# A graph-transformer kernel on one core: initial loads divided by partitions, and the edge lists loaded behind the first round of x

## The chip, the cores and the metric

The kernel runs on one core of one Trainium2 chip. The metric is the time of one execution on the device, in microseconds (us). The kernel before was timed in three runs; one further execution was recorded by the hardware profiler, and all rows below come from that one.

## The reference

The input is `x`, 3125 nodes of 256 features, and a list of 53125 edges (`src`, `dst`), sorted by `dst`; it holds 25000 random edges in both directions and a loop at each node.

```
xn  = layernorm(x)
x   = x + gnn(xn) + mix(xn)
out = x + ffn(layernorm(x))

gnn: h = silu(xn @ W_in.T + b_in); term = out = h
     for i in 1..6: term = segment_sum(term[src], dst) / degree / i; out += term
     result out @ W_out.T + b_out
mix: linear attention with 8 heads (k and v normalised per head), gelu, two products
ffn: two of eight experts, chosen from the mean of all nodes; layernorm
```

## The kernel before, in words

The 3125 nodes are cut into 25 tiles of 125 nodes, one node per partition; five tiles are a round, so there are five rounds. `x1` holds x as 125 partitions of 25 tiles of 256 words.

*Start (L347 to L358).* SyncE issues, in this order, the constants `cst`, the five rounds of x (one load each, 125 partitions, 640 KB, semaphore `x_in[r]`), and the two edge lists `dst` and `src`. Each list lies in SBUF as 128 rows of 536 words that overlap: row p starts at edge 416 p. Rows 0 to 126 (FULLP = 127) are one load (L354) and the last, shorter row of 293 words is another (L357). Then follow the constants `grp` (L358), a wait for `code_ready`, the write of the windows to DRAM (L362), and twelve weights (L378). ScalarE's own queue loads `w_kv` and `b_kv` (L541, L542), `w_in`, and three bias rows spread over 125 partitions (L547, semaphore `token_in`); the last of these is what GpSimd's L461 waits for.

*Vector engine (L757 to L898).* VectorE centres `w_kv` (L771 to L773), takes the statistics of x round 0 (L780) when `x_in[0]` has come, and waits for `token_in` before it normalises five tiles (L795). It then waits for both edge lists and packs them into `code` (L897). After that comes the first token round, in which tiles 0 to 3 each are followed by the statistics of one more round of x (L860, L778), each with a wait on `x_in[r]`.

*Token round (L849, L564, L464, L308).* For each tile TensorE turns the next tile (L1289), multiplies by `w_in` (L1318) and by `w_kv` (L1323). VectorE adds the bias (L854, `h_biased`) and copies keys and values (L864); ScalarE applies silu and squares (L575, L579); GpSimd adds the residual and copies the turned tile (L470 to L475). TensorE may start tile n only when VectorE has added the bias of tile n - 1, as both share one PSUM bank.

*Graph tables.* `windows` is a DRAM copy of `code` in overlapping windows of 128 edges. In rounds 1 and 2 VectorE compares the groups of nodes with samples of `dst` (L814) and so finds the first window of each group; after L912 GpSimd gathers one window per group (L483). From them come counts of edges between tiles of nodes, as fp8 matrices.

*Copy of h (L382, L383).* When all 25 tiles of `acc` hold silu's result, SyncE writes `acc`, 125 partitions, 3.2 MB, to DRAM (`term_dram`). The copy is read only if a count can't be held in fp8. VectorE waits for it at L1002, ahead of the one-hots (L938) of tile 2.

*Rest.* Six diffusion steps (L1413, then L1502, the long stretch of the kernel), with the count matrices reloaded from DRAM by SyncE, the mixer's products beside the first steps, then the two experts (L1597, L1615) and the output.

Of the kernel before, what the change touches and what calls it, by code (L numbers as in the profile page):

```python
# [33 lines left out]
N, D, E = 3125, 256, 53125  # L34
P = 125
T = N // P
R = 5
ROUNDS = T // R
# [14 lines left out]
EC = 416  # L53
ECH = EC + W - AL
NS = EC // AL
PAD = 4095
FULLP = (E - ECH) // EC + 1
# [5 lines left out]
SAMPLES = (5, 5, 5, 5, 6)  # L63
assert 2 * sum(SAMPLES) == NS
REST = G - 512
N_WEIGHTS = 12
MAGIC = 12582912.0
Y_SCALE = 2.0 ** 11
# [31 lines left out]
def gps_kernel(nc, a, out):  # L100

    ctx = ExitStack()
    with ctx:
        def sb(name, shape, dt=F32):
            return ctx.enter_context(nc.sbuf_tensor(name, shape, dt))
# [4 lines left out]
        def sem(name):  # L110
            return ctx.enter_context(nc.semaphore(name))
# [9 lines left out]
        x1 = sb("x1", [P, T, D])  # L121
        acc = sb("acc", [P, T, D])
# [147 lines left out]
        def banks(b, n=1):  # L270

            return ps[:, b:b + n, :].rearrange("p b c -> p (b c)")
# [29 lines left out]
        S = names  # L302
# [3 lines left out]
        x_in = [sem(f"x_in{r}") for r in range(ROUNDS)]  # L306
# [5 lines left out]
        x_v, out_v, term_v = rounds_view(a["x"]), rounds_view(out), rounds_view(term_dram)  # L312
# [30 lines left out]
        def _(sp):  # L343
# [1 line left out]
                sp.sem_inc(slot_out[j], 16)  # L345
                sp.sem_inc(out_in[j], 16)
            sp.dma_start(cst[:, :], a["const"][:, 0:C_GRP]).then_inc(S["cst_in"], 16)  # L347
            for r in range(ROUNDS):
                sp.dma_start(x1[:, R * r:R * r + R, :], x_v[:, R * r:R * r + R, :]).then_inc(x_in[r], 16)  # L349

            sp.wait_ge(S["pad_set"], 2)
            for lst, name in ((di, "dst"), (si, "src")):
                src = a[name]
                sp.dma_start(lst[0:FULLP, :], bass.AP(src.tensor, 0, [[EC, FULLP], [1, ECH]])).then_inc(S["edges_in"], 16)  # L354
                for p in range(FULLP, 128):
                    n = E - EC * p
                    sp.dma_start(lst[p:p + 1, 0:n], bass.AP(src.tensor, EC * p, [[n, 1], [1, n]])).then_inc(S["edges_in"], 16)  # L357
            sp.dma_start(grp, a["const"][:, C_GRP:C_NODE]).then_inc(S["const_in"], 16)  # L358

            sp.wait_ge(S["code_ready"], 1)  # L360
# [5 lines left out]
            for dst, src in ((wq_t[:, :, :], a["w_q_t"].rearrange("(k p) f -> p k f", p=128)),  # L366
# [12 lines left out]
                loads += 1  # L379
            assert loads == N_WEIGHTS  # L380

            sp.wait_ge(S["silu_done"], 2 + T)  # L382
            sp.dma_start(term_v, acc[:, :, :]).then_inc(S["h_kept"], 16)  # L383

            with sp.Fori(0, ROUNDS) as i:
                for j in range(R):
# [25 lines left out]
            with sp.If(bad == 1):  # L412
                sp.dma_start(src_all, a["src"].rearrange("(p e) -> p e", p=P)).then_inc(S["gen_init"], 16)
                sp.dma_start(dst_all, a["dst"].rearrange("(p e) -> p e", p=P)).then_inc(S["gen_init"], 16)
                sp.dma_start(node_row, a["const"][0:P, C_NODE:C_END]).then_inc(S["gen_init"], 16)
                sp.wait_ge(S["h_kept"], 16)
                sp.dma_start(acc[:, :, :], term_v).then_inc(S["gen_init"], 16)
                with sp.Fori(0, STEPS) as k:
                    sp.wait_ge(S["gen_step"], k + 1)
                    sp.dma_start(term_v, sums[:, :, 0:D]).then_inc(S["gen_stored"], 16)  # L420
                sp.wait_ge(S["gen_stored"], 16 * STEPS)
# [20 lines left out]
                                 fin[:, j, :]).then_inc(out_in[j], 16)  # L442
            for j in range(R):
                sp.wait_ge(out_in[j], 16 + 16 * ROUNDS)
            sp.wait_ge(S["h_kept"], 16)


        @block.gpsimd
# [90 lines left out]
        def _(act):  # L539
# [51 lines left out]
            for d in range(GD):  # L591
                act.wait_ge(S["row_done"], d + 1)
                act.activation(of_place[:, d, 0:512], banks(3 + d)[0:1, :], ACT.Copy).then_inc(S["row_kept"], 1)
            act.wait_ge(S["row_done"], GD + 1)
            act.activation(of_place[:, 0:GD - 1, 512:G], banks(0)[0:1, 0:REST * (GD - 1)].rearrange("p (d g) -> p d g", d=GD - 1),
                           ACT.Copy).then_inc(S["row_kept"], 1)
            act.activation(of_place[:, GD - 1, 512:G], banks(4)[0:1, 0:REST], ACT.Copy).then_inc(S["row_kept"], 1)

# [143 lines left out]
        def _(dve):  # L742
# [32 lines left out]


            def statistics(r):
                dve.wait_ge(x_in[r], 16)  # L778
                for j in range(R):
                    dve.bn_stats(st[:, R * r + j, :], x1[:, R * r + j, :]).then_inc(S["stats"], 1)  # L780

            def deviations(t0, t1, times):
# [4 lines left out]
                norm_back(link, s, lnu[:, t0:t1], mean[:, t0:t1], rstd[:, t0:t1])  # L787

            statistics(0)
            deviations(0, R, 1)  # L790
            dve.wait_ge(S["wkv_ready"], 1)


            def normalize(n, j):
                dve.tensor_scalar(xn[:, j, :], x1[:, bass.ds(n, 1), :].rearrange("p o f -> p (o f)"),  # L795
                                  mean[:, bass.ds(n, 1)], rstd[:, bass.ds(n, 1)],
                                  ALU.subtract, ALU.mult).then_inc(S["xn_ready"], 1)
# [94 lines left out]
            dve.wait_ge(S["token_in"], 16 * 4)  # L892
            for j in range(R):
                normalize(j, j)
            dve.wait_ge(S["edges_in"], 16 * 2 * (1 + 128 - FULLP))

            dve.scalar_tensor_tensor(code[:, :], si[:, :], 4096.0, di[:, :], ALU.mult, ALU.add).then_inc(S["code_ready"], 1)  # L897
            token_round(0, False, first=True)  # L898
# [48 lines left out]
            with dve.Fori(0, ROUNDS) as i:  # L947
                for j in range(R - 1):
                    n = R * i + j
# [34 lines left out]
            klink = Links(dve, S["dve_kv"], ROUNDS)  # L984
            dve.wait_ge(S["weights_in"], 16 * N_WEIGHTS)
            dve.wait_ge(S["kv_summed"], T)
# [12 lines left out]
                klink(dve.scalar_tensor_tensor(kvs[:, 0, :], kvs[:, 1, :], lncol[:, 1:2], kvs[:, 0, :], ALU.mult, ALU.add))  # L999
                dve.scalar_tensor_tensor(kv_bd[:, c, :], kvs[:, 0, :], 1.0 / N, mask, ALU.mult, ALU.mult).then_inc(S["kvbd_ready"], 1)  # L1000
            link(dve.memset(orr, 0))
            dve.wait_ge(S["h_kept"], 16)  # L1002
            for j in range(2, R):
                one_hots(j)
                first_step(j - 2, j - 2)
# [24 lines left out]
            with dve.Fori(0, ROUNDS) as i:  # L1030
                for j in range(R):
                    n = R * i + j
# [20 lines left out]
            with dve.If(bad == 1):  # L1053
# [5 lines left out]
                with dve.Fori(0, STEPS) as k:  # L1059
# [3 lines left out]
                    with dve.Fori(0, EP) as e:  # L1063
                        n = EP * k + e
# [209 lines left out]
        def _(pe):  # L1274
# [57 lines left out]
            def head_products(i):  # L1332

                for j in range(R):
                    pe.wait_ge(S["kvn_ready"], R * i + j + 1)
                    for c in range(KC):
                        add(banks(1)[:, 129 * c:129 * c + 129], kvn[:, j, c, 0:128], kvn[:, j, KC + c, :])
                    add(banks(2)[:, 0:KC * 129], ones[0:P, :],
                        kvn[:, j, KC:2 * KC, :].rearrange("p b f -> p (b f)")).then_inc(S["kv_summed"], 1)
# [37 lines left out]
            for d in range(GD - 1):  # L1377
                mm(banks(0)[0:1, REST * d:REST * d + REST], ones16[:, :], oh_l[:, d, 512:G], start=True, stop=True)
            mm(banks(4)[0:1, 0:REST], ones16[:, :], oh_l[:, GD - 1, 512:G], start=True, stop=True).then_inc(S["row_done"], 1)
            head_products(4)  # L1380
# [60 lines left out]
            pe.wait_ge(S["batch_out"], 4 + NB * T)  # L1441
            pe.wait_ge(S["weights_in"], 16 * N_WEIGHTS)
            for c in range(KC):
# [213 lines left out]
```

## Time and profile before

| | us |
|---|---|
| median of three runs | 1454.58 |
| lowest and highest | 1452.22, 1456.47 |
| the profiled execution's own time | 1458.0 |
| its span, first to last instruction | 1456.1 |
| TensorE busy | 1318.2 (91%) |
| VectorE busy | 661.4 (45%) |
| ScalarE busy | 436.1 (30%) |
| mean granted clock of TensorE | 0.957 |

In the rows PE is TensorE's matmul, PEld its weight load, DVE VectorE, ACT ScalarE, POOL GpSimd, and SPq the queue of SyncE, whose entries are issues of transfers; an issue's duration is not the transfer's. "DMA share" is the mean busy share of the core's 16 DMA engines. The granted clock is a share of 2.4 GHz, with 0.50 for 1.2 GHz. `region` and `big` are two large buffers with many uses: `di`, `si` and `code` all print as `region`, and so do `grp`, `xn` and the one-hots. The profiled execution's time lies 1.9 us above its span.

### The profile page before, as it was taken

To read this page: it belongs to the slowest core of one execution; us is meant where nothing else is said; L and a number is where in the kernel's file an instruction comes from. 1 tells how busy PE (TensorE), PEld (TensorE's weight loads), DVE (VectorE), ACT (ScalarE), POOL (GpSimd) and SP (SyncE) were. 2 spreads that over 40 slices of the span, in tenths; PEclk is the share of its full clock that TensorE was granted. 3 is DMA by queue.
4 is the path that set the end of the run, shared out by engine and by line. 5 is a ranking of instruction groups with operands and counts; after the bars stand their busy time and mean duration, and the time that the engine had idled before them with its cause. 6 is when DMAs were issued, how large, how long until landed. Compare 5 with 4: busy or idle time off the path is not lost.

```text
span 1456.1 us, 20833 instructions
## 1 busy us (share of the span) xinstructions
PE 1318.2 (91%) x6449; PEld 712.5 (49%) x6449; DVE 661.4 (45%) x1375; ACT 436.1 (30%) x813; POOL 118.7 (8%) x183
## 2 busy tenths in 40 slices
PE   3279867999999989999999999999999999838997
PEld 2135544555555565444444444444444555416775
DVE  2379686555555422222222222222222555557676
ACT  0133364444454421111111111111112222235644
POOL 2032531000000000000000000000000000004221
PEclk9689997999999999999999999999999999959999
DMA  4310021111111110222222222222222111020000
GB/s 131 115 48 1 9 79 33 34 41 36 33 35 42 34 55 31 72 74 76 75 71 74 77 73 72 74 77 74 72 74 74 59 60 61 0 65 19 18 25 28
DMA packets 42107, 80.18 MB, mean 55 GB/s; under 512 B 2350, under 2 KB 21971, under 8 KB 42074
## 3 DMA queue, kind: packets, MB, share of 16 engines
q1 hardware_dynamic: 40596, 78.01, 16.1%
q10 hardware_dynamic: 1078, 1.43, 0.3%
q0 software_dynamic: 400, 0.33, 0.1%
q8 instruction: 17, 0.28, 0.1%
q14 instruction: 16, 0.13, 0.0%
HBM read 59.95 MB, written 19.81 MB: 55 GB/s over the span
## 4 chain that ended last, share of the span: by engine, by line
PE 78%; DVE 7%; issue 5%; ACT 4%; SPq 3%; DMA 2%; POOL 1%; DVEq 0%; ACTq 0%; POOLq 0%
PE ps L1502 46%; PE ps L1397 10%; PE ps L1413 9%; PE ps L1615 4%; ACT big L719 2%; SPq L349 2%; PE ps L1483 2%; DMA region<-in_src 1%; PE ps L1547 1%; PE ps L1597 1%; PE ps L1464 1%; PE ps L1323 1%; PE ps L1284 1%; PE ps L1289 1%; ACT big L724 1%
## 5 line engine op out<-in xcount | busy, mean ns | idle before, releaser
L1502 PE MATMUL ps<-big,region 125*128 125x512 f16 x3125 | 678.4, 379 | 0.0
L1502 PEld LDWEIGHTS ps<-big,region 125*128 125x128 fp8e4 x3125 | 305.6, 98 | 363.5
L960 DVE SCALAR_TENSOR_TENSOR region<-ps,deg,region 125x256 f32<-125x256 f32 x125 | 60.3, 482 | 376.4 <-ACT region L611 376.4
L611 ACT ACTIVATE region<-ps,deg 125x256 f32<-125x256 f32 x150 | 70.9, 473 | 444.5 <-PE ps L1502 441.3
L1397 PE MATMUL ps<-region 128*128 128x125 f16 x625 | 170.7, 405 | 10.4 <-DVE deg L980 10.4
L1413 PE MATMUL ps<-big,region 125*128 125x512 f16 x625 | 167.8, 387 | 0.0
L627 ACT ACTIVATE region<-ps 125x375 fp8e4<-125x375 f32 x200 | 118.7, 594 | 148.5 <-PE ps L1397 147.3
L938 DVE TENSOR_TENSOR region<-region 128x3072 f16<-128x3072 f16 (+1 forms) x50 | 99.8, 1998 | 73.0 <-PE ps L1397 72.3
L1397 PEld LDWEIGHTS ps<-region 128*128 128x128 f16 x625 | 87.5, 140 | 67.2 <-DVE deg L980 10.5
L1413 PEld LDWEIGHTS ps<-big,region 125*128 125x128 fp8e4 x625 | 67.5, 108 | 68.5 <-issue 1.1
L526 POOL COPY acc<-region 125x256 f32 x25 | 10.0, 400 | 1043.1 <-ACT region L688 1043.1
L1597 PE MATMUL ps<-xt_all,big 128*128 (+1 forms) x480 | 71.4, 309 | 7.6 <-ACT big L719 5.7
L971 DVE TENSOR_TENSOR big<-region,big 125x256 f32 (+1 forms) x125 | 53.2, 425 | 54.7 <-ACT big L617 43.4
L617 ACT ACTIVATE big<-region 125x256 f32 (+1 forms) x125 | 51.6, 413 | 79.0 <-DVE region L960 79.0
L1615 PE MATMUL ps<-big 128*125 128x256 f16 x600 | 67.6, 273 | 4.6 <-ACT big L724 2.5
L964 DVE SCALAR_TENSOR_TENSOR acc<-region,coef,acc 125x256 f32 (+1 forms) x125 | 60.6, 484 | 20.0 <-DVE region L960 8.2
L1615 PEld LDWEIGHTS ps<-big 128*125 128x125 f16 x600 | 65.1, 137 | 6.8 <-ACT big L724 3.5
L1318 PE MATMUL ps<-w_in,region 128*125 128x256 f32 x100 | 29.5, 422 | 37.4 <-DVE big L854 37.4
L1597 PEld LDWEIGHTS ps<-xt_all,big 128*128 128x128 f16 x480 | 36.9, 101 | 40.6 <-ACT big L719 9.9
L1323 PE MATMUL ps<-w_kv,region 128*125 128x512 f32 x100 | 54.9, 678 | 0.0
L1289 PE MATMUL ps<-cst,region 125*128 125x125 f32 x150 | 31.3, 292 | 21.3 <-DVE region L795 13.0
L1214 DVE SCALAR_TENSOR_TENSOR big<-big,region 128x625 f16<-128x625 f32 x40 | 36.9, 922 | 28.1 <-ACT big L724 27.9
(241 smaller groups left out, 990.4 us busy)
## 6 DMA issues: line engine op xcount, KB each, us to landing
region<-counts SPq DMA_DIRECT2D x125, 390.6 KB
counts<-region SPq DMA_DIRECT2D x25, 390.6 KB
windows<-region SPq DMA_DIRECT2D x1, 3328.0 KB, 14.3
x<-in_x SPq DMA_DIRECT2D x5, 625.0 KB
term_dram<-acc SPq DMA_DIRECT2D x1, 3125.0 KB
out<-region SPq DMA_DIRECT2D x25, 125.0 KB
big<-in_e_w SPq DMA_DIRECT2D x4, 512.0 KB, 3.7
w_kv<-in_w_kv ACTq DMA_DIRECT2D x1, 512.0 KB, 3.7
```

The lines of the kernel that those rows point to most:

```text
L611: act.activation(lo_part[:, j, :], banks(j % 3)[0:P, D:2 * D], ACT.Copy, scale=deg[0:P, bass.ds(at, 1)]).then_inc(S["low_part"], 1)
L627: act.activation(to[:, :, GD * g:GD * (g + size)].rearrange("p c (s l) -> p s c l", l=GD), banks(4 + b % 4)[0:P, 0:size * P].rearrange("p ...
L938: dve.tensor_tensor(oh[h][:, :, :, 0:size], iota_g[:, :, 0:size].rearrange("p (o m) g -> p o m g", o=1).to_broadcast([128, 2, 128, size]), ...
L960: dve.scalar_tensor_tensor(u_sum[:, j, :], banks(j % 3)[0:P, 0:D], deg[0:P, bass.ds(at, 1)], lo_part[:, j, :], ALU.mult, ALU.add).then_inc ...
L964: dve.scalar_tensor_tensor(xa, u_sum[:, j, :], coef[0:P, bass.ds(k, 1)], xa, ALU.mult, ALU.add).then_inc(S["acc_done"], 1)
L971: dve.tensor_tensor(nxt[:, D:2 * D], u_sum[:, j, :], nxt[:, 0:D], ALU.subtract).then_inc(S["split_ready"], 1)
L1323: ins = mm(banks(6 + j % 2)[0:P, :], xt[:, j, c, :], w_kv[:, c, :], start=(c == 0), stop=(c == KC - 1))
L1397: ins = mm(banks(4 + b % 4)[:, P * s:P * s + P], oh[h][:, 1, :, g + s], oh[h][:, 0, 0:P, g + s], start=True, stop=True)
L1413: ins = mm(banks(j % 3)[:, :], stage[0:P, j, 128 * c:128 * c + 128].bitcast(F8), u[0][:, c, :], start=(c == 0), stop=(c == T - 1))
L1502: ins = mm(banks(j % 3)[:, :], stage[0:P, j, 128 * c:128 * c + 128].bitcast(F8), u[src][:, c, :], start=(c == 0), stop=(c == T - 1))
L1597: ins = mm(banks(b, 2)[:, col:col + size], w[:, e, c, to], y[:, c, bass.ds(R * P * i + col, size)], start=(k == 0), stop=(k == 3 * KC - 1))
L1615: ins = mm(banks(4 + j % 4)[0:P, 0:D], h[:, e, m, to], w[:, e, m, :], start=(k == 0), stop=(k == len(terms) - 1))
```

## The change

Each of the five loads of x becomes two, over partitions 0 to 119 and 120 to 124, on the same semaphore `x_in[r]`, which VectorE now awaits at 32. Each edge list is loaded in three parts, rows 0 to 111, 112 to 126 and the last row. The order on SyncE becomes `cst`, x round 0, the wait for `pad_set`, both lists, x rounds 1 to 4, `grp`. The copy of h is written in the same two parts as x. All waits on these semaphores are raised to match; the bytes and the computation stay the same.

```diff
--- before.py
+++ after.py
@@ -63,6 +63,9 @@
 SAMPLES = (5, 5, 5, 5, 6)
 assert 2 * sum(SAMPLES) == NS
 REST = G - 512
+TOKEN_PARTS = ((0, 120), (120, P))
+EDGE_PARTS = ((0, 112), (112, FULLP), (FULLP, 128))
+assert FULLP == 127
 N_WEIGHTS = 12
 MAGIC = 12582912.0
 Y_SCALE = 2.0 ** 11
@@ -345,16 +348,20 @@
                 sp.sem_inc(slot_out[j], 16)
                 sp.sem_inc(out_in[j], 16)
             sp.dma_start(cst[:, :], a["const"][:, 0:C_GRP]).then_inc(S["cst_in"], 16)
-            for r in range(ROUNDS):
-                sp.dma_start(x1[:, R * r:R * r + R, :], x_v[:, R * r:R * r + R, :]).then_inc(x_in[r], 16)
-
+
+            def x_load(r):
+                for p0, p1 in TOKEN_PARTS:
+                    sp.dma_start(x1[p0:p1, R * r:R * r + R, :], x_v[p0:p1, R * r:R * r + R, :]).then_inc(x_in[r], 16)
+
+            x_load(0)
             sp.wait_ge(S["pad_set"], 2)
             for lst, name in ((di, "dst"), (si, "src")):
                 src = a[name]
-                sp.dma_start(lst[0:FULLP, :], bass.AP(src.tensor, 0, [[EC, FULLP], [1, ECH]])).then_inc(S["edges_in"], 16)
-                for p in range(FULLP, 128):
-                    n = E - EC * p
-                    sp.dma_start(lst[p:p + 1, 0:n], bass.AP(src.tensor, EC * p, [[n, 1], [1, n]])).then_inc(S["edges_in"], 16)
+                for p0, p1 in EDGE_PARTS:
+                    n = ECH if p1 <= FULLP else E - EC * p0
+                    sp.dma_start(lst[p0:p1, 0:n], bass.AP(src.tensor, EC * p0, [[EC if p1 <= FULLP else n, p1 - p0], [1, n]])).then_inc(S["edges_in"], 16)
+            for r in range(1, ROUNDS):
+                x_load(r)
             sp.dma_start(grp, a["const"][:, C_GRP:C_NODE]).then_inc(S["const_in"], 16)
 
             sp.wait_ge(S["code_ready"], 1)
@@ -380,7 +387,8 @@
             assert loads == N_WEIGHTS
 
             sp.wait_ge(S["silu_done"], 2 + T)
-            sp.dma_start(term_v, acc[:, :, :]).then_inc(S["h_kept"], 16)
+            for p0, p1 in TOKEN_PARTS:
+                sp.dma_start(term_v[p0:p1], acc[p0:p1, :, :]).then_inc(S["h_kept"], 16)
 
             with sp.Fori(0, ROUNDS) as i:
                 for j in range(R):
@@ -413,7 +421,7 @@
                 sp.dma_start(src_all, a["src"].rearrange("(p e) -> p e", p=P)).then_inc(S["gen_init"], 16)
                 sp.dma_start(dst_all, a["dst"].rearrange("(p e) -> p e", p=P)).then_inc(S["gen_init"], 16)
                 sp.dma_start(node_row, a["const"][0:P, C_NODE:C_END]).then_inc(S["gen_init"], 16)
-                sp.wait_ge(S["h_kept"], 16)
+                sp.wait_ge(S["h_kept"], 16 * len(TOKEN_PARTS))
                 sp.dma_start(acc[:, :, :], term_v).then_inc(S["gen_init"], 16)
                 with sp.Fori(0, STEPS) as k:
                     sp.wait_ge(S["gen_step"], k + 1)
@@ -442,7 +450,7 @@
                                  fin[:, j, :]).then_inc(out_in[j], 16)
             for j in range(R):
                 sp.wait_ge(out_in[j], 16 + 16 * ROUNDS)
-            sp.wait_ge(S["h_kept"], 16)
+            sp.wait_ge(S["h_kept"], 16 * len(TOKEN_PARTS))
 
 
         @block.gpsimd
@@ -775,7 +783,7 @@
 
 
             def statistics(r):
-                dve.wait_ge(x_in[r], 16)
+                dve.wait_ge(x_in[r], 16 * len(TOKEN_PARTS))
                 for j in range(R):
                     dve.bn_stats(st[:, R * r + j, :], x1[:, R * r + j, :]).then_inc(S["stats"], 1)
 
@@ -892,7 +900,7 @@
             dve.wait_ge(S["token_in"], 16 * 4)
             for j in range(R):
                 normalize(j, j)
-            dve.wait_ge(S["edges_in"], 16 * 2 * (1 + 128 - FULLP))
+            dve.wait_ge(S["edges_in"], 16 * 2 * len(EDGE_PARTS))
 
             dve.scalar_tensor_tensor(code[:, :], si[:, :], 4096.0, di[:, :], ALU.mult, ALU.add).then_inc(S["code_ready"], 1)
             token_round(0, False, first=True)
@@ -999,7 +1007,7 @@
                 klink(dve.scalar_tensor_tensor(kvs[:, 0, :], kvs[:, 1, :], lncol[:, 1:2], kvs[:, 0, :], ALU.mult, ALU.add))
                 dve.scalar_tensor_tensor(kv_bd[:, c, :], kvs[:, 0, :], 1.0 / N, mask, ALU.mult, ALU.mult).then_inc(S["kvbd_ready"], 1)
             link(dve.memset(orr, 0))
-            dve.wait_ge(S["h_kept"], 16)
+            dve.wait_ge(S["h_kept"], 16 * len(TOKEN_PARTS))
             for j in range(2, R):
                 one_hots(j)
                 first_step(j - 2, j - 2)
```

## Rows read from the trace of the kernel before

**Rows 1.** The page: GB/s moved by the DMA engines, in 40 slices of 36.4 us.

```profile
GB/s 131 115 48 1 9 79 33 34 41 36 33 35 42 34 55 31 72 74 76 75 71 74 77 73 72 74 77 74 72 74 74 59 60 61 0 65 19 18 25 28
```

**Rows 2.** The chain of waits, 0 to 62 us: start, us, what.

```profile
39.31 19.95 DMA region<-in_src
```

**Rows 3.** The table of waits, 0 to 120 us: total, times, longest (us).

```profile
POOL xt_all L475 <- ACT region L561: 72.3, 9, 37.2
...
DVE region L897 <- DMA region<-in_src: 36.6, 1, 36.6
...
PE ps L1318 <- DVE big L854: 32.7, 1, 32.7
```

**Rows 4.** Windows: busy us of each engine (its instructions), granted clock, DMA share, GB/s.

```profile
20.00:25.00 5.00, 3.87 (x10) 2.61 (x11) 2.60 (x6) 2.04 (x3) 4.02 (x7) 1.00 0.34 121
...
40.00:45.00 5.00, 0.00 (x0) 0.00 (x0) 0.00 (x0) 0.00 (x0) 0.00 (x0) 0.50 0.06 25
...
65.00:70.00 5.00, 5.00 (x20) 3.09 (x19) 4.43 (x11) 1.55 (x4) 2.45 (x4) 1.00 0.98 290
...
75.00:80.00 5.00, 4.06 (x9) 2.64 (x10) 3.42 (x8) 2.63 (x5) 3.71 (x6) 0.52 0.71 204
```

**Rows 5.** The timeline of SyncE's queue: start, us, engine, line, transfer.

```profile
1.81 25.10 SPq L349 DMA_DIRECT2D x<-in_x  x5
...
39.31 10.62 SPq L357 DMA_DIRECT2D region<-in_src  x1
...
60.03 0.64 SPq L362 DMA_DIRECT2D windows<-region  x1
```

**Rows 6.** The timeline, 10 to 28 us; in brackets the idle time before and its releaser.

```profile
10.41 1.76 DVE L773 TENSOR_TENSOR w_kv<-w_kv,wsum 128x1536 f32<-128x1536 f32 x1
16.45 1.73 DVE L780 BATCH_NORM_STATS2 st<-x 125x6 f32<-125x256 f32 x5 [4.29 <-DMA x<-in_x]
16.57 0.72 POOL L461 TENSOR_TENSOR b_add<-b_add 125x256 f32<-125x256 f32 x1 [14.61 <-DMA b_add<-in_b]
...
20.11 2.53 DVE L795 TENSOR_SCALAR region<-x,mean,rstd 125x256 f32<-125x256 f32 x5
...
23.97 3.61 PE L1323 MATMUL ps<-w_kv,region 128*125 128x512 f32 x4
...
27.38 0.41 PE L1289 MATMUL ps<-cst,region 125*128 125x125 f32 x2
```

**Rows 7.** The timeline, 59 to 71 us.

```profile
59.28 0.72 DVE L897 SCALAR_TENSOR_TENSOR region<-region 128x536 f32<-128x536 int32 x1 [36.64 <-DMA region<-in_src]
...
60.25 1.72 DVE L780 BATCH_NORM_STATS2 st<-x 125x6 f32<-125x256 f32 x5
...
60.48 2.04 PE L1318 MATMUL ps<-w_in,region 128*125 128x256 f32 x4 [32.69 <-DVE big L854]
...
62.31 3.21 PE L1323 MATMUL ps<-w_kv,region 128*125 128x512 f32 x4
...
65.56 0.69 DVE L864 TENSOR_TENSOR big<-ps,w_kv 125x512 f32<-125x512 f32 x1 [0.94 <-PE ps L1323]
...
66.44 1.88 PE L1323 MATMUL ps<-w_kv,region 128*125 128x512 f32 x4
...
70.90 1.72 DVE L780 BATCH_NORM_STATS2 st<-x 125x6 f32<-125x256 f32 x5
```

**Rows 8.** The copy of h: its issue, the window behind it, the one-hots behind its wait.

```profile
194.04 0.27 SPq L383 DMA_DIRECT2D term_dram<-acc  x1
...
222.00:230.00 8.00, 3.73 (x17) 2.34 (x18) 4.82 (x12) 2.34 (x4) 1.94 (x3) 0.50 0.00 0
...
240.19 1.96 DVE L938 TENSOR_TENSOR region<-region 128x3072 f16<-128x3072 f16 x1
```

**Rows 9.** The gather from the windows (timeline), and the write of the windows (DMA issues).

```profile
149.68 1.41 POOL L483 DMA_INDIRECT region<-windows,region  x1 [15.81 <-DVE region L912]
...
windows<-region SPq DMA_DIRECT2D x1, 3328.0 KB, 14.3
```

## The prediction

> **What bounds the kernel now.** I read the page's forty slices first, for the outline. The core moves 131 and 115 GB/s in the first two slices of 36.4 us each and little afterwards [rows 1], so the divided loads matter at the start and hardly elsewhere. The chain of waits says who holds the start: up to 59.9 us it consists of SyncE issuing loads and of one landing, that of `src`, with 19.95 us in one piece [rows 2]. The table of waits names the victim. VectorE's L897, which packs the two edge lists into `code`, waits 36.6 us for `src`, and the TensorE product L1318 waits 32.7 us, because VectorE's bias add L854 stands behind L897 in program order [rows 3]. GpSimd stands 37.2 us as well [rows 3], and from 28 to 59 us no engine computes anything; a window out of the middle shows zeros throughout [rows 4].
>
> The windows say why the lists are late. While x comes in (125 partitions), the DMA engines are busy 0.34 of the time, that is 5.4 of 16, at 121 GB/s; while the lists come in (127 partitions) they are busy 0.06, one engine, at 25 GB/s; while the windows are written from 128 partitions, 0.98 at 290 GB/s [rows 4]. So the count follows the partitions: 5 divides 125, only 1 divides 127, 16 divides 128. SyncE's queue has a second part in it. Its five x loads hold the issue from 1.8 to 27 us, and only then come the lists, whose last issue ends at 49.9 us [rows 5]. The working is x 3.2 MB at 121 GB/s, 26 us, then two lists of 272 KB (with the 1.2 KB rows) at 25 GB/s, 22 us.
>
> **The change part by part.**
>
> *Engines for each part.* No row shows 120, 112 or 15 partitions. The bounds for 120 are 5 engines (nothing gained) and 16. I take 15, the largest divisor up to 16, since 125, 127 and 128 all fit that reading; 112 then runs on 16, 15 on 15, 5 on 5. The Trainium skill, page "DMA: Bandwidth & Descriptors", section "Why a DMA increments its semaphore by 16 and not by 1", states this as a rule: the largest count up to 16 that divides the slowest dimension of both sides. By that rule the numbers are the ones just taken; the trace agrees at 125, 127 and 128 and cannot show the others.
>
> *x, round 0.* 614 KB over 15 engines is 41 KB each, and 25.6 KB over 5 adds 5 KB on engines 0 to 4. With `cst` (12 KB) ahead, SyncE's share of such an engine is 58 KB. ScalarE's queue competes: 1.05 MB on 16 engines and three rows spread to 125 partitions (384 KB on 5 engines), 142 KB on each of engines 0 to 4. Before, x round 0 had 128 + 12 KB there, and both queues finished together: the statistics started at 16.45 us and GpSimd's sum, which needs the last of ScalarE's loads, at 16.57 us [rows 6]. That is 282 KB in some 14 us, 20 GB/s, so the queues share evenly. After, x round 0 is in when 116 KB have passed, about 6.3 us at 18.5 GB/s (290 GB/s over 15.7 engines [rows 4]), so near 9.5 us. VectorE is busy until 12.17 us with the weights [rows 6]; the statistics start there, not at 16.45.
>
> *The token weights.* Now all 16 engines are loaded. 284 KB at 18.5 GB/s instead of 20 put the end of ScalarE's loads at about 17.5 us; bounds are 16.4 (as before) and 19.5 (if the 2 KB rows of the lists win more turns). The path from statistics to normalisation was 16.45 to 20.11, 3.66 us [rows 6], so without the weights it would be ready at 15.8. The normalisation L795 starts at 17.5, 2.6 us earlier. This wait takes over from x.
>
> *The edge lists.* 240 KB over 16 and 32 KB over 15 engines, twice, are 34 KB per engine behind round 0. They are in when 184 to 188 KB have passed, 10 us of traffic, so near 14 us. VectorE asks after five normalisations (2.53 us [rows 6]), at 20.0. The wait costs nothing, with 6 us of cover, and `code` is done at 20.8 instead of 60.0.
>
> *What comes next.* VectorE no longer holds TensorE, so TensorE's own order decides. It ended its third pair of transposes at 27.79 us and then stood until 60.48 [rows 6, 7]. Shifted by 2.6 it ends at 25.2, and L1318 of token 1 starts there: 35.3 us gained. The clock adds a little. The row 20:25 shows a granted 1.00 (2.4 GHz) while the four L1323 products took 3.61 us, against 1.88 us at 66.44 where it is also 1.00 [rows 4, 6, 7]; I go by durations and take 1.2 GHz for the first. The pair of transposes at 27.38 took 0.41 us and the idle stretch then brought 0.50. At 60.48 token 1 started slow: 2.04 and 3.21 us [rows 7]. After, the stretch has no hole, so token 1 may run at full speed, 1.03 and 1.88 us. Not all 2.3 us count, since VectorE is busy with its own work most of the time up to its second L864: it waited 0.94 us for TensorE there [rows 7], and by the shifted times it will wait about as long again at the first. Bounds are 0 and +1.9; I take +1.2, because the clock had risen by 27.4 after 6.8 us of work, and the work now starts 2.6 us sooner.
>
> *The later rounds of x.* Now behind the lists, engines 0 to 4 must pass 276 KB for round 1 (17 to 18.4 us) and 46 KB more for each further round (2.1 to 2.5 us), so round 4 is in by 23 to 26 us. The four groups of statistics started between 60.25 and 70.90 [rows 7]; shifted by 36.5 they ask from 23.8 to 34.4. The cover is at least 3 us and costs nothing; without it each microsecond late in a round delays VectorE by one.
>
> *Issues.* Seven more loads go through SyncE ahead of the constants: five of x, two of the lists; two issues that nothing held up took 0.27 and 0.64 us [rows 5, 8], so seven are 2 to 4.5 us. SyncE is through by about 12 us if nothing holds it, and its next duty, the windows, waits for `code` at 20.8. The windows write, 14.3 us to landing [rows 9], then ends near 36 to 40. Who needs it is GpSimd, whose gather came at 149.68 after 15.81 us of waiting for VectorE's L912, not for this write [rows 9], so it shifts whole.
>
> *The copy of h.* Issued at 194.04, it had ended by 222, where the DMA share is 0.00; VectorE's wait for it stands ahead of the one-hots at 240.19 [rows 8]. 18 us of cover, so a faster copy gains nothing, and the second issue (0.3 us) is hidden as well. If the cover were gone, the one-hots of tile 2 and TensorE's counts would queue behind it.
>
> **Sum.** 35.3 + 1.2 = 36.5 us. On the profiled execution, 1458.0 us with a span of 1456.1, that is 1421.5; the median of the three runs is 3.4 us lower, and taken from it the result is 1418.
>
> **The rivals.**
>
> *Order helps, the division of x does not.* 120 + 5 partitions stay on five engines. The lists still follow round 0, in by 18 us; `code` then follows at 23.4 the old normalisation, and TensorE continues at 27.8 (32.7 us gained). But x arrives every 5.3 us, round 4 at 39.2 against a need at 38.2, costing 1. Gain 31.7, time 1423. For it: no row shows 120. Against: the 128 partition row uses all engines. The Trainium skill, same page, section "Rules for kernel authors", says of transfers to disjoint partition halves "Don't bother — they serialize". By it the division of x would be worth nothing, and the time would be that of this rival. The rule presumes that both halves already use all 16 engines; the trace does not agree for 125 partitions, where 5.4 were busy.
>
> *The lists stay slow.* Their rows go through one engine in spite of 112. Sharing with ScalarE until 17.5 us, engine 0 has 460 KB left, 18.4 us at 25 GB/s, `code` at 36 instead of 59.3: gain 23, time 1431. Against: 16 divides 112.
>
> *x late or weights late.* Both at their upper ends: normalisation at 19.5 and statistics 1 to 2 us short of data, clock not risen. Gain 31 to 33, time 1422 to 1424.
>
> *Slower.* The place is the copy of h. If the divided store falls on one engine, 3.2 MB at 25 GB/s take 128 us; issued at 157.5, it lands at 285.5, while VectorE asks at 203.7. It stands 82 us, 36.5 are gained before, the net is 45 lost, time 1500. It decides from a store of 83 us (39 GB/s) on. Against: 125 partitions already had five engines, and 5 divides 120.
>
> *Not what it says.* The wait at L897 ends by something other than the lists. The 0.06 share and the landing at its end speak against it. Time 1454.
>
> **How the numbers follow.** Forecast 0.80; order alone 0.07; slow lists 0.04; late x or weights 0.06; slower 0.02; nothing 0.01. The forecast's own bounds are a gain of 33.3 (weights at 19.5, no clock) to 38.8 (weights at 16.4, the full 1.9 and 0.5 of rounding), with 2 to 3 us for the scatter of the three runs (1452.2 to 1456.5) and for the clock's later changes, such as the one after 75 us, where 0.52 was granted [rows 4]. That is 1413 to 1424; to take in half of the side cases I go to 1411 to 1426. A measurement of this kernel can tell 0.3% (4.4 us) from no change. All cases but the last two are far beyond it: faster 0.97, same 0.01, slower 0.02.
>
> **What the changed profile would show.** DMA share near 0.9 between 5 and 20 us, and none of the long stretch at 0.06. L780 first at about 12.2, L795 at about 17.5 behind a load of ScalarE's, L897 at about 20 without a wait, L1318 of token 1 at 25. From the gather on, everything the same as before less 36 to 37 us. Wrong would be: share still 0.34 under x (first rival); L897 waiting for a list (second); L780 waiting for x in its later groups (third); VectorE idle at L938 for `term_dram` (slower); or the gain of the start given back further on, where the windows write or the clock falls elsewhere.

## The result, and the profile after

The changed kernel took 1420.92 us (median of four runs, 1418.69 to 1423.48), the kernel before 1453.65 us beside it. The ratio is 0.9774, its 95% interval 0.9753 to 0.9795 (such pairs in brackets below are ratios to the kernel before with their intervals): 32.7 us less. The profiled execution took 1422.1 us with a span of 1420.0. It was repeated in two later comparisons, with medians of 1418.38 and 1422.45 us; so medians of this one kernel lie 4 us apart from comparison to comparison, and smaller differences are read below from profiles.

The page of the changed kernel, GB/s in 40 slices (now of 35.5 us; compare [rows 1]):

```profile
GB/s 234 67 0 10 86 21 40 36 34 34 37 39 38 68 0 75 73 77 72 77 72 75 75 72 77 71 76 74 73 78 69 58 58 55 0 67 19 18 25 29
```

The load that ran through two slices and into a third is now in the first slice, with most of the write of the windows. The windows of the changed kernel say how (columns as in [rows 4]):

```profile
5.00:10.00 5.00, 1.85 (x8) 1.85 (x9) 1.84 (x2) 0.41 (x1) 0.00 (x0) 1.00 1.02 229
10.00:15.00 5.00, 3.18 (x16) 2.91 (x14) 4.28 (x8) 0.00 (x0) 0.00 (x0) 1.00 1.05 208
15.00:20.00 5.00, 0.00 (x0) 0.00 (x0) 1.71 (x10) 0.21 (x1) 0.00 (x0) 1.00 1.05 243
20.00:25.00 5.00, 2.66 (x8) 2.01 (x9) 3.75 (x6) 1.65 (x3) 3.61 (x5) 1.00 0.97 214
```

The last two columns are to be read together. The share went from 0.34 to about 1.0, three times as many engines, but the rate only from 121 to 208 to 243 GB/s, about twice. With five engines one carried 22 GB/s, with sixteen some 14.

The timeline of the changed kernel at the places of [rows 5 to 7]; line numbers are shifted by about 8 (L788 statistics, L803 normalisation, L905 packing of the lists, L872 keys and values, L1326 and L1331 the two products):

```profile
6.10 15.80 SPq L354 DMA_DIRECT2D x<-in_x  x8
...
13.61 1.73 DVE L788 BATCH_NORM_STATS2 st<-x 125x6 f32<-125x256 f32 x5 [0.65 <-DMA x<-in_x]
20.86 0.72 POOL L469 TENSOR_TENSOR b_add<-b_add 125x256 f32<-125x256 f32 x1 [18.90 <-DMA b_add<-in_b]
20.91 2.93 DVE L803 TENSOR_SCALAR region<-x,mean,rstd 125x256 f32<-125x256 f32 x5 [3.68 <-DMA b_add<-in_b]
...
23.77 0.90 DVE L905 SCALAR_TENSOR_TENSOR region<-region 128x536 f32<-128x536 int32 x1
...
28.84 1.03 PE L1326 MATMUL ps<-w_in,region 128*125 128x256 f32 x4
...
29.70 1.88 PE L1331 MATMUL ps<-w_kv,region 128*125 128x512 f32 x4
...
31.88 0.67 DVE L872 TENSOR_TENSOR big<-ps,w_kv 125x512 f32<-125x512 f32 x1
...
37.20 1.72 DVE L788 BATCH_NORM_STATS2 st<-x 125x6 f32<-125x256 f32 x5
```

Three things are to be seen. L905 has no bracket: the wait of 36.6 us is gone. L803 has one that was not there before, 3.68 us, released by `b_add`, a load of ScalarE's queue; normalisation starts 0.8 us later than before the change (20.91 against 20.11 [rows 6]), although the statistics start 2.8 us sooner. And the last statistics stand at 37.20 against 70.90 [rows 7]: 33.7 us gained where the loads end. Behind it the shift stays nearly the same at most places. The gather's release, VectorE's L920, stands at 115.32 against 149.19 (33.9), the one-hots behind the wait for the copy of h at 205.64 against 240.19 (34.6), the span is 36.1 shorter. Between these places it moves with TensorE's granted clock. The products of L1369, now L1377, run slower than before, and the shift falls below 33 us there. First the window of the kernel before, then that of the changed kernel:

```profile
197.00:200.00 3.00, 2.28 (x10) 1.03 (x9) 2.47 (x7) 2.76 (x4) 0.00 (x0) 0.69 0.34 117
164.00:167.00 3.00, 3.00 (x10) 1.21 (x9) 2.38 (x7) 2.75 (x4) 0.00 (x0) 0.50 0.89 197
```

### The profile page after: what moved, and what is told of

Read it like the earlier page. It is cut to its first block, busy times and chain, and to the rows that moved or that the text cites. A ratio compares the mean times of both kernels' runs of the same rounds, so it can differ in the third digit from the quotient of the medians.

```text
span 1420.0 us, 20841 instructions
## 1 busy us (share of the span) xinstructions
PE 1313.0 (92%) x6449; PEld 709.9 (50%) x6449; DVE 661.1 (47%) x1375; ACT 436.2 (31%) x813; POOL 119.3 (8%) x183
## 4 chain that ended last, share of the span: by engine, by line
PE 80%; DVE 8%; issue 5%; ACT 4%; DMA 2%; POOL 1%; ACTq 0%; DVEq 0%; SPq 0%; POOLq 0%
PE ps L1510 48%; PE ps L1405 10%; PE ps L1421 10%; PE ps L1623 4%; ACT big L727 2%; PE ps L1491 2%; PE ps L1555 1%; DMA b_add<-in_b 1%; PE ps L1472 1%; PE ps L1605 1%; PE ps L1331 1%; PE ps L1297 1%; PE ps L1326 1%; ACT big L732 1%; PE ps L1292 1%
## 5 line engine op out<-in xcount | busy, mean ns | idle before, releaser
L1605 PE MATMUL ps<-xt_all,big 128*128 (+1 forms) x480 | 71.0, 308 | 7.5 <-ACT big L727 5.7
L1605 PEld LDWEIGHTS ps<-xt_all,big 128*128 128x128 f16 x480 | 36.7, 101 | 40.3 <-ACT big L727 9.9
L1331 PE MATMUL ps<-w_kv,region 128*125 128x512 f32 x100 | 51.4, 639 | 0.0
L1297 PEld LDWEIGHTS ps<-cst,region 125*128 125x128 f32 x150 | 20.4, 148 | 42.6 <-DVE region L803 15.3
```

Source lines behind the costliest of these rows:

```text
L1297: ins = pe.transpose(to[:, 128 * c:128 * c + P], src[:, 128 * c:128 * c + 128], ident[0:P, 0:P])
L1331: ins = mm(banks(6 + j % 2)[0:P, :], xt[:, j, c, :], w_kv[:, c, :], start=(c == 0), stop=(c == KC - 1))
L1605: ins = mm(banks(b, 2)[:, col:col + size], w[:, e, c, to], y[:, c, bass.ds(R * P * i + col, size)], start=(k == 0), stop=(k == 3 * KC - 1))
```

## The experiments

Beside the times, each is read at two places: the packing of the lists, and the last group of statistics, behind which x no longer matters.

| kernel | median us (range) | packing | last statistics |
|---|---|---|---|
| before | 1453.7 to 1455.5 | 59.28 | 70.90 |
| changed | 1418.4 to 1422.5 | 23.77 | 37.20 |
| order alone | 1443.8 (1441.2 to 1445.9) | 38.17 | 59.58 |
| division alone | 1427.3 (1426.0 to 1427.9) | 28.42 | 40.44 |
| x and h whole | 1427.1 (1423.3 to 1428.2) | 23.00 | 41.00 |
| lists whole | 1436.5 (1435.1 to 1438.4) | 39.41 | 51.44 |
| bias rows divided | 1417.6 (1415.6 to 1418.6) | 19.06 | 31.79 |
| x held back | 1416.4 (1415.1 to 1418.2) | 19.83 | 33.33 |
| both of these | 1413.5 (1413.0 to 1416.3) | 19.19 | 31.68 |

For "before" and "changed" the range is that of the medians of the comparisons. The next four take the change apart, the last three take up what it left. Three further runs, two of the copy of h in one piece and one with hardly any copy, stand at the end of the section. "Theory" in the expectations is what the author held to be true; a "rival" is another explanation that would give another time.

**Order alone.**

```diff
-TOKEN_PARTS = ((0, 120), (120, P))
-EDGE_PARTS = ((0, 112), (112, FULLP), (FULLP, 128))
+TOKEN_PARTS = ((0, P),)
+EDGE_PARTS = ((0, FULLP), (FULLP, 128))
```

> Only the order is changed: the lists stand behind the first round of x, nothing is divided (x and the copy of h on 125 partitions, lists 127 + 1). Theory (landing of the lists is set by their place and their number of engines, and x must then keep up): the first round is in at 16.4 us as before, the lists run on one engine at 25 GB/s for 22 us and are in near 38.5, so VectorE packs them some 20 us sooner; but the later rounds of x share that engine and follow at 43.5, 49, 54 and 59.5 us, so the last group of statistics starts near 59.5 instead of 70.9. Time about 1442. Rival (the order alone brings the gain): last statistics near 38, time about 1421. Rival (division alone brings it): time as before, 1454.

It took 1443.83 us (ratio 0.9922, 0.9898 to 0.9946), and the theory's times at the start hold to half a microsecond; the time is 2 us above its 1442. Its timeline:

```profile
38.17 0.72 DVE L905 SCALAR_TENSOR_TENSOR region<-region 128x536 f32<-128x536 int32 x1 [15.70 <-DMA region<-in_src]
38.80 0.42 DVE L862 TENSOR_TENSOR big<-ps,b_in 125x256 f32<-125x256 f32 x1
43.33 1.73 DVE L788 BATCH_NORM_STATS2 st<-x 125x6 f32<-125x256 f32 x5 [4.10 <-DMA x<-in_x]
...
59.58 1.73 DVE L788 BATCH_NORM_STATS2 st<-x 125x6 f32<-125x256 f32 x5 [2.10 <-DMA x<-in_x]
```

The lists come 21 us sooner, and then every group of statistics waits for its round of x: of 21 us gained, 10 are given back. One wait has taken the place of the other.

**Division alone.**

```diff
-            x_load(0)
+            for r in range(ROUNDS):
+                x_load(r)
             sp.wait_ge(S["pad_set"], 2)
 ...
-            for r in range(1, ROUNDS):
-                x_load(r)
```

> Only the division is changed: all five rounds of x stand ahead of the lists, as before. Theory: x at about 230 GB/s is in by 20 us, the lists 2.5 us later, near 23 to 25; VectorE asks for them at 23.8 in the changed kernel, so at most 1 to 2 us are lost against it: time 1420 to 1423. Rival (the order carries a good part of the gain): lists in near 35, time 1430 or more.

It took 1427.28 us (0.9811, 0.9792 to 0.983), between the two. The lists came at 28.4, not at 23 to 25:

```profile
18.69 2.93 DVE L802 TENSOR_SCALAR region<-x,mean,rstd 125x256 f32<-125x256 f32 x5 [2.39 <-DMA b_add<-in_b]
28.42 0.72 DVE L904 SCALAR_TENSOR_TENSOR region<-region 128x536 f32<-128x536 int32 x1 [6.79 <-DMA region<-in_src]
```

With the division in place, the order is worth 3.2 us at the last statistics and 4.8 to 8.9 us by the medians; by the theory it would have been 1 to 2. The error is in the rate: the lists stand behind 3.2 MB of x and ScalarE's 1.4 MB. The old order has an advantage too: ScalarE's bias rows, which end the wait ahead of the normalisation, are in by 18.7 us, 2.2 us sooner than in the changed kernel, where the lists and their longer rows pass beside them.

**Lists divided, x and the copy of h whole.**

```diff
-TOKEN_PARTS = ((0, 120), (120, P))
+TOKEN_PARTS = ((0, P),)
```

> The changed kernel with x and the copy of h in one piece (125 partitions), the lists divided and placed behind the first round. Theory: the bias rows are in at 16.6 as before (the changed kernel: 20.9), normalisation at 20.1, the lists in by 19, packing at 22.7; x round 4 in at 39.5 against a need at 38, so the last statistics start at 38 to 40 (changed kernel 37.2): time 1421 to 1424. Rival (the division of x carries most of the gain): last statistics past 45, time 1430 or more.

It took 1427.11 us (0.9804, 0.9781 to 0.9827), 3 us above the expectation. Its bias rows came early, and x late:

```profile
16.48 0.72 POOL L469 TENSOR_TENSOR b_add<-b_add 125x256 f32<-125x256 f32 x1 [14.52 <-DMA b_add<-in_b]
16.89 1.73 DVE L788 BATCH_NORM_STATS2 st<-x 125x6 f32<-125x256 f32 x5 [4.84 <-DMA x<-in_x]
...
20.54 2.53 DVE L803 TENSOR_SCALAR region<-x,mean,rstd 125x256 f32<-125x256 f32 x5
23.00 0.90 DVE L905 SCALAR_TENSOR_TENSOR region<-region 128x536 f32<-128x536 int32 x1
...
34.23 1.73 DVE L788 BATCH_NORM_STATS2 st<-x 125x6 f32<-125x256 f32 x5 [1.74 <-DMA x<-in_x]
...
41.00 1.73 DVE L788 BATCH_NORM_STATS2 st<-x 125x6 f32<-125x256 f32 x5 [3.20 <-DMA x<-in_x]
```

The bias rows are in at 16.5 us (GpSimd's sum), 4.4 us sooner than in the changed kernel, so the normalisation is 0.4 us ahead although x round 0 came 3.3 us later (16.89 against 13.61). While x is on five engines, each of them carries 22 GB/s instead of some 14. From round 2 on the statistics wait for x. So dividing x is worth only 3.8 us at the last statistics (41.00 against 37.20), once the lists are out of the way. The copy of h is whole in this kernel as well; what that does is asked at the end of this section.

**x divided, lists whole.**

```diff
-EDGE_PARTS = ((0, 112), (112, FULLP), (FULLP, 128))
+EDGE_PARTS = ((0, FULLP), (FULLP, 128))
```

> The changed kernel with each list in 127 + 1 partitions again; x divided, order new. Theory: 544 KB of lists go through engine 0 behind 58 KB of cst and x and beside 142 KB of ScalarE's loads, in by 33 to 36 us; packing there instead of at 23.8, rounds 1 to 4 of x soon after: time 1430 to 1433. Rival (the lists never were the bound, x was): time 1421.

It took 1436.48 us (0.9881, 0.9862 to 0.9901). The direction is the theory's, but the lists come some 3 us later than the latest time it gave, and the time is 3.5 us above its 1433:

```profile
39.41 0.72 DVE L905 SCALAR_TENSOR_TENSOR region<-region 128x536 f32<-128x536 int32 x1 [19.03 <-DMA region<-in_src]
```

and its window from 15 to 20 us:

```profile
15.00:20.00 5.00, 1.13 (x5) 0.77 (x6) 3.48 (x11) 0.59 (x2) 2.08 (x3) 1.00 0.07 25
```

That is the lists on their one engine, share 0.07. So the division of the lists is the largest single part: taken back, it costs 14.2 us of the gain at the last statistics (51.44 against 37.20). The parts can't be added. Taken back one at a time they cost 14.2 (lists), 3.8 (x) and 3.2 us (order), 21 in all, of a gain of 33.7: with one of them gone, the other two still remove much of the wait.

**Who set the new start: the bias rows divided.** The theory here was that ScalarE's three bias rows (125 partitions, so five engines) had become the bound, slowed by SyncE's traffic. The packets of ScalarE's queue (q10: packets, MB, share) between 10 and 15 us, first of the kernel before:

```profile
q1 hardware_dynamic: 298, 0.30, 17.2%
q10 hardware_dynamic: 298, 0.29, 16.7%
```

and of the changed kernel:

```profile
q1 hardware_dynamic: 707, 0.89, 89.6%
q10 hardware_dynamic: 148, 0.15, 14.9%
```

Beside three times the traffic of SyncE's (q1), ScalarE's queue moves half as much in the same time. The edit (in place of one load for each row; the waits on `token_in` are raised to match):

```diff
+            for dst, name in ((b_in[:, :], "b_in"), (b_add[:, 0, :], "b_out"), (b_add[:, 1, :], "b2")):
+                for p0, p1 in TOKEN_PARTS:
+                    act.dma_start(dst[p0:p1, :], row(a[name], p1 - p0, D)).then_inc(S["token_in"], 16)
```

> The changed kernel with the three bias rows of ScalarE's queue divided 120 + 5 too. Theory (since the change the last of these rows, 142 KB deep on each of engines 0 to 4 and sharing them with x and the lists, is what the start waits for, until 20.9): the engines carry 92 KB of that queue, the rows are in by 14 to 17, and the path of the statistics, ready at 17.2, takes over; normalisation at 17.2 to 17.5, 3.5 us earlier: 1417. Rival (all 16 engines together are the limit, so spreading the rows shifts nothing): rows still in at 20 to 21, time unchanged.

The rows were in at 14.1 us, the wait at the normalisation was gone (VectorE began it at 16.6, before the expected 17.2 to 17.5), and the packing stood 4.7 us earlier than in the changed kernel, the last statistics 5.4:

```profile
14.14 0.72 POOL L469 TENSOR_TENSOR b_add<-b_add 125x256 f32<-125x256 f32 x1 [12.19 <-DMA b_add<-in_b]
...
16.61 2.52 DVE L802 TENSOR_SCALAR region<-x,mean,rstd 125x256 f32<-125x256 f32 x5
19.06 0.90 DVE L904 SCALAR_TENSOR_TENSOR region<-region 128x536 f32<-128x536 int32 x1
```

Its profiled execution took 1415.57 us against 1420.23 of the changed kernel beside it. The medians, 1417.6 (0.9745, 0.973 to 0.976) and 1418.38 (0.9759, 0.9737 to 0.9781), don't tell the two apart.

The changed kernel beside it, repeated:

> The changed kernel once more, as the yardstick of the three beside it on the same chip: normalisation near 20.9 us behind the last bias row, 1419 to 1423.

Normalisation at 20.94, as expected; the median, 1418.38, is 0.6 us below the range.

**The same bound, taken away from the other side: x held back.**

```diff
+            sp.wait_ge(S["token_in"], 16 * 4)
             for r in range(1, ROUNDS):
                 x_load(r)
```

> The changed kernel in which SyncE waits for ScalarE's loads before it issues rounds 1 to 4 of x. Theory (traffic of x slows the bias rows): rows in by 15 to 17, normalisation at 17.2 to 17.5; round 1 of x then in at 19 to 20, round 4 at 28 to 30, against needs of 21.7 and 33: 3.5 us gained, 1417. Rival (the rows are slow by themselves, or x now comes late): normalisation at 20 or later, or a wait for x in the statistics, time the same or slower.

```profile
16.92 0.72 POOL L470 TENSOR_TENSOR b_add<-b_add 125x256 f32<-125x256 f32 x1 [14.97 <-DMA b_add<-in_b]
...
19.83 0.90 DVE L906 SCALAR_TENSOR_TENSOR region<-region 128x536 f32<-128x536 int32 x1
21.48 0.42 DVE L863 TENSOR_TENSOR big<-ps,b_in 125x256 f32<-125x256 f32 x1 [0.76 <-PE ps L1327]
22.77 1.73 DVE L789 BATCH_NORM_STATS2 st<-x 125x6 f32<-125x256 f32 x5 [0.86 <-DMA x<-in_x]
```

Without the later rounds of x beside them the same undivided rows are in at 16.9 instead of 20.9: x slowed them by 4 us. Of the 3.9 us gained at the packing, the first two late rounds of x take back 0.9 each (round 1 is in at 22.8 us, not at 19 to 20); TensorE's clock, high sooner, gave as much again, and the last statistics stand 3.9 us earlier. Median 1416.43 us (0.9736, 0.972 to 0.9751), 2 us under the changed kernel's beside it, with intervals that overlap.

**Both.** The two edits together.

> Bias rows divided and rounds 1 to 4 of x held until ScalarE's loads are in. Theory (with the rows in at 14.1 the path of the statistics is the bound, 16.5): holding x back adds nothing to the divided rows; first statistics at 12.8, packing at 19, 1416 to 1418. Rival (the rows still held the start): earlier than that by 1 us or more.

```profile
16.74 2.53 DVE L803 TENSOR_SCALAR region<-x,mean,rstd 125x256 f32<-125x256 f32 x5
19.19 0.90 DVE L905 SCALAR_TENSOR_TENSOR region<-region 128x536 f32<-128x536 int32 x1
```

The profile is that of the divided rows alone, to 0.2 us, as the theory has it. The median, 1413.53 us (0.9719, 0.9701 to 0.9736), is the lowest of all, 2.5 us below the expected range, and lies 8.9 us under the changed kernel's in the same comparison, whose interval (0.9761 to 0.9794) it doesn't touch. The profiled spans differ by 4.5 us (1418.4 and 1413.9), which is about what the start explains (4.9 us at the last statistics). The rest is open. One part of it is the clock: of the five executions of this kernel the three with a mean granted clock of 0.972 took 1413.0 to 1413.5 us, the two with 0.969 took 1415.9 and 1416.3, and the profiled one is of the latter.

**The copy of h in one piece, twice.** The waits on `h_kept` go back to 16 with it.

```diff
-            for p0, p1 in TOKEN_PARTS:
-                sp.dma_start(term_v[p0:p1], acc[p0:p1, :, :]).then_inc(S["h_kept"], 16)
+            sp.dma_start(term_v, acc[:, :, :]).then_inc(S["h_kept"], 16)
```

> The changed kernel with the copy of h in one piece of 125 partitions. Theory (18 us of cover): the copy takes 26 us instead of 17 and nobody waits: time as the changed kernel, within 2 us. Rival (the divided copy gave part of the gain): 3 us or more slower.

The first time it took 1423.24 us (0.9786, 0.9769 to 0.9802), 4.9 us above the changed kernel, which looked like the rival. In its profile nobody waits for the copy, but the same products take nearly twice as long at one place. The timeline of the changed kernel, repeated beside it:

```profile
168.41 0.60 PE L1292 MATMUL ps<-big,ones 125*128 125x258 f32 x2
168.85 0.61 PE L1292 MATMUL ps<-big 125*128 125x129 f32 x4
```

and of the kernel with the whole copy:

```profile
168.26 1.07 PE L1291 MATMUL ps<-big,ones 125*128 125x258 f32 x2
169.12 1.07 PE L1291 MATMUL ps<-big 125*128 125x129 f32 x4
```

with the granted clock in the windows of the changed kernel

```profile
160.00:164.00 4.00, 0.70 (x2) 0.24 (x3) 3.93 (x12) 1.21 (x3) 0.00 (x0) 0.66 0.56 128
164.00:170.00 6.00, 6.00 (x27) 4.22 (x26) 3.38 (x9) 5.77 (x6) 0.00 (x0) 0.66 0.88 196
```

and of the other

```profile
160.00:164.00 4.00, 0.94 (x5) 0.36 (x5) 3.93 (x11) 1.27 (x3) 0.00 (x0) 1.00 0.24 84
164.00:170.00 6.00, 5.28 (x21) 4.19 (x20) 3.01 (x7) 5.77 (x6) 0.00 (x0) 0.54 0.34 119
```

TensorE had stood idle for most of 160 to 164 us in both. In the one (the changed kernel) the clock had fallen to 1.2 GHz before 164 us and was back sooner, in the other it fell and rose later, over the products that VectorE waits for. From VectorE's decoding step L849 (L848 where the line numbers are one less) to its third scaling of keys and values (L895, L894) it is 12.7 us in the one, 14.1 in the other. It is 14.1 as well in "division alone" and in "bias rows divided", where the copy is divided too. So at this place the copy is not the cause. The repetition and the kernel that writes hardly any copy were to settle it:

> The whole copy of h again. It came out 4.9 us above the changed kernel, of which the profile shows 2.1, both in stretches where TensorE's granted clock rose later. Theory (clock, by chance): this time within 2 us of the changed kernel's median. Rival (the undivided copy really costs 3 to 5 us): 1422 to 1424 again.

> The changed kernel with only the last 5 partitions of the copy of h written; the other 120 are left out (they are read only on the path for counts that fp8 can't hold, which these inputs don't take). Theory (the copy is covered and disturbs nobody): like the changed kernel, 1418 to 1421. Rival (the copy costs time beside TensorE's and VectorE's work, and the whole copy more than the divided one): faster than the changed kernel by 2 us or more.

> The changed kernel a third time, as the yardstick beside the three others: 1418 to 1421. Its single runs so far lie between 1417.6 and 1424.7; by the theory that TensorE's granted clock changes at other moments from run to run, they spread like that again.

The whole copy took 1419.61 us this time (0.9757, 0.974 to 0.9775), hardly any copy 1422.3 (0.9774, 0.9756 to 0.9793), the changed kernel 1422.45 (0.9777, 0.9761 to 0.9794). The order is turned round: the copy's form is worth nothing that can be told by medians, though the theories' ranges were missed by 1 to 1.5 us here, and the whole copy's distance of 2 us from the changed kernel by 0.8. The profiles say the same of the place at 164 us, but not that it is chance from execution to execution. All three profiled executions of the changed kernel have 12.7 us there; both of the whole copy have 14.1, and so has the kernel with hardly any copy. What makes the clock fall later in the one than in the other is not shown.

## Why the prediction was right

The forecast was 1418 us in a range of 1411 to 1426, by a gain of 36.5 us; measured were 1420.9 and 32.7. Step by step:

*Engines for each part.* Right. The share is about 1.0 where it was 0.34, with 120 + 5 and 112 + 15 + 1 partitions. The trace's updates of the semaphores by transfers are more exact than a share: a round of x has 6 before and 22 after, the two lists have 8 and 68. One update for each engine and one more for each load that uses fewer than 16 would give just these: 5 engines, then 15 + 5; 1 + 1 for each list, then 16 + 15 + 1. The Trainium skill's rule ("DMA: Bandwidth & Descriptors", section "Why a DMA increments its semaphore by 16 and not by 1") is borne out by both. The rule of the same page against dividing by partitions (section "Rules for kernel authors") does not hold here, where the undivided load was on 5 engines and not on 16: undivided x took 1427.1, divided x 1418.4 to 1422.5.

*x, round 0.* Too early, with little effect. It was to be in at 9.5 us and VectorE to start at 12.2 behind the weights; x came at 13.6, 4 us late, of which VectorE's work on the weights hid all but 0.65 us, and the weights themselves were ready 0.8 us later, because `cst` landed later.

*The token weights.* The mechanism was right (the prediction said that this wait takes over from x), the size was off: 17.5 us, bounds 16.4 to 19.5, measured 20.9. The step took 18.5 GB/s for each engine, a rate read from the write of the windows, where the loads ran at 13 to 15 (208 to 243 GB/s over 16 engines). At 15 GB/s its 284 KB take 19 us and, begun near 2 us, end at 21: the rate alone explains the size. Normalisation started 0.8 us later than before instead of 2.6 earlier, which is 3.4 of the missing microseconds; the first of the five normalisations took 0.4 us longer.

*The lists, the later rounds of x, the copy of h, the windows.* All covered, as said. The lists were late as well, complete at 17.0 us by their semaphore's last update instead of near 14, but VectorE asked at 23.8, so the cover was 6.8 us against the 6 claimed. Round 4 of x was complete at 29.6 instead of 23 to 26, with VectorE asking at 37.2. All of these loads were 3 to 7 us later than forecast; only the bias rows had no cover. SyncE's issues of x were through at 21.9 us, not at 12: eight of them took 15.8 us. The windows waited for `code` anyway.

*The clock.* Taken at +1.2 within 0 to 1.9. Token 1's products ran at 1.03 and 1.88 us, the full speed of the row at 66.44 us. L1326 of token 1 came 31.6 us earlier (60.48 to 28.84), the second L872 33.7 us earlier (65.56 to 31.88): 2.0 us, just above the upper bound.

So the sum at the end of the loads is 33.7 against 36.5: the start was 3.7 us too good and the clock 0.8 too poor. The two medians then differ by 32.7 and the two profiled spans by 36.1. That the median came so near the forecast owes something to this: the misses had opposite signs. What lies between 33.7 and the other two goes with the clock's changes further on, as far as the windows above and the spread of one kernel's executions (1418.7 to 1423.5) show; it was not traced to the end.

*The rivals.* "Order helps, the division of x does not" was put at 1423, with the lists divided; the kernel that does just this took 1427.1, since x round 4 was needed at 38 and came at 41. "Lists stay slow" was put at 1431 and took 1436.5. Each was cheap by 4 to 6 us. Nothing of the slower rival was seen: the divided copy is issued at 160.9 and over soon after 180 us, as the windows of the changed kernel show,

```profile
164.00:170.00 6.00, 6.00 (x25) 3.94 (x24) 3.56 (x9) 5.75 (x6) 0.00 (x0) 0.62 0.89 198
...
176.00:180.00 4.00, 4.00 (x20) 3.57 (x19) 4.00 (x3) 4.00 (x11) 3.85 (x3) 0.65 0.42 97
180.00:190.00 10.00, 2.96 (x34) 2.48 (x33) 10.00 (x18) 4.71 (x12) 8.49 (x13) 0.78 0.01 2
```

at a share of 0.89, where the rival had one engine; VectorE asks at 205.6.

## What to carry to other kernels

Read the DMA share beside the partition count of each load: 125 partitions ran on 5 engines and 127 on one, and a part of 120 or 112 brings the rest into play. Undo the parts one by one in thought, in order of who waits last: here, each taken back alone, the lists were worth 14 us, x itself 4 and the order 3, of a gain of 34 at the last statistics. And when a queue is made faster, look at the other queue that shares its engines, as its small loads may become the new wait; dividing them the same way, or holding back what is needed later, gave 4 to 5 us at the start. By medians that was 1 and 2 us, within the scatter, and 9 with both, of which the start explains about 5.

## What the runs showed of the hardware

Sixteen busy engines did not carry three times what five did: 208 to 243 GB/s at a share near 1.0 against 121 at 0.34, for rows of mostly 1 KB. The write of the windows reached 290 at 0.98 [rows 4]; why loads of x are slower than that is open.

A load in one queue is slowed by traffic in another on the same engines: three bias rows landed at 20.9 us beside all of x, at 16.9 with x held back, and at 14.1 when divided. By the Trainium skill, "DMA: Bandwidth & Descriptors", section "Issuing engines are not separate DMA queues", the transfers of all issuing engines interleave on the same sixteen DMA engines, which fits.

TensorE's granted clock fell after an idle stretch at a moment that differed between kernels whose work for TensorE is the same at that place: before 164 us in one and after it in the other, which was worth 1.4 us. Two profiled executions of one kernel, the changed one, differ too; here at the same place of the experts (L1605):

```profile
1300.00:1306.00 6.00, 4.38 (x21) 2.21 (x22) 3.60 (x5) 5.10 (x7) 3.23 (x4) 0.72 0.15 44
1300.00:1306.00 6.00, 5.24 (x37) 2.70 (x38) 3.66 (x4) 5.76 (x8) 2.50 (x4) 1.00 0.15 44
```

The two spans are 1420.0 and 1418.2 us. Three medians of this kernel lay between 1418.4 and 1422.5, so an edit worth less than some 4 us can't be judged by a median here.
